# Moving the second norm to VectorE, reordering setup and lead, and giving each item of a step a round of its own

### Which function is being tuned?

```python
def attn(x):                       # x = layernorm(x)
    q, k, v = split_heads(x @ Wq + bq), split_heads(x @ Wk + bk), split_heads(x @ Wv + bv)
    scores = einsum('bhqd,bhkd->bhqk', q, k) / sqrt(16)
    scores = where(abs(i - j) <= half, scores, -1e30)   # half <= 60, computed from x and alpha
    out = einsum('bhqk,bhkd->bhqd', softmax(scores), v)
    return merge_heads(einsum('bhqd,hdk->bhqk', out, W_o)) @ Wfc + bfc

def ffn(X):                        # X = layernorm(x)
    gating = softmax(X @ Wg + bg)
    top = argsort(gating)[..., -2:]
    h = silu((X @ W1 + b1) * (X @ W3 + b3))             # for each of 8 experts
    expert_outputs = h @ W2 + b2
    return sum(gating[top] * expert_outputs[top]) @ Wf + bf

x = x + attn(layernorm(x))
x = x + ffn(layernorm(x))
```

### What does the change do?

The expert products made in setup drop from four to one (`EARLY`); four of the fourteen halves of the others are made at the end of the lead and ten in step -1. `b2 @ Wf` is made for the eight rows themselves and spread over the partitions by a later transfer, the bias row is finished in the lead, and the fills of `ks` and `v` are shared out anew between VectorE, GpSimd and ScalarE. The lead interleaves batches 0 and 1. The second norm, and the scaling of the expert weights before they are split, go from ScalarE to VectorE. Every item of a batch or an expert gets a round of its own, counted from round 0 of the batch's own step, for each engine.

```diff
--- before.py
+++ after.py
-EARLY = 4
-LATE_ROUNDS = (4, 5, 7, 10, 11, 13, 14, 15)
+EARLY = 1
+LEAD_HALVES = 4
+LATE_ROUNDS = (1, 2, 3, 4, 5, 6, 9, 10, 11, 12)
...
-V_AT, T_AT, D_AT, QK_AT, G_AT, M_AT = (0, 1), (2, 3), (4, 5), (6, 7, 8, 9), (10, 11), (6, 13)
-RANK_AT, LOGITS_AT, TURN_AT = 12, 14, 15
-STAGES = (("V", 1, V_AT), ("M", 1, M_AT), ("T", 3, T_AT), ("QK", 3, QK_AT), ("D", -1, D_AT), ("G", -1, G_AT + (LOGITS_AT, TURN_AT)),
-          ("R", -2, (RANK_AT,)))
...
+V_AT = (-9, -8)
+T_AT = (-37, -36)
+QK_AT = (-34, -33, -32, -31)
+M_AT = (-10, -3)
+D_AT = ((20, 20), (21, 21))
+G_AT = (32, 33)
+RANK_AT = (47,)
+LOGITS_AT = (34,)
+TURN_AT = (35,)
+XN_AT = (-44, -43)
+X2N_AT = (24, 25)
+HIGH_AT = (35,)
+EXP_AT = (36,)
+XL_AT = (-36, -35)
+TAKE_AT = (9, 17)
+DIVIDE_AT = (10, 18)
+TURN_BACK_AT = (11, 19)
+RESIDUAL_AT = (21, 22)
+STATS2_AT = (22, 23)
+LG_AT = (36,)
+GATES_AT = (37,)
+CHOOSE_AT = (45, 46)
+PLACE_AT = (48,)
+STATS1_AT = (-57, -53)
+LOW_AT = (34,)
+SCATTER_AT = (52, 60)
+PROMPT_AT = (47, 50)
+NOTE_AT = (47,)
+SPLIT_AT = (-34, -33, -29, -31)
+NORM2_AT = (24,)
+NORM1_AT = (-53,)
+LOAD_AT = (-4, -6, -2)
+SQUARE_AT = (4, 5, 6)
+SPREAD_AT = (7, 9)
+MAGS_AT = (12,)
+ALL_AT = (15,)
+WSCALE_AT = (17,)
+SCALE_AT = (20, 21, 22)
+LOWW_AT = (21, 23, 25)
+STACK_AT = (-28, -28, -20, -20)
+STAGE_AT = (-32, -29)
+LOADX_AT = (-74,)
+HIGHST_AT = (24,)
+LOWST_AT = (26,)
+MROW_AT = (-6, 1)
+STORE_AT = (24,)
+D_OPENS = tuple(at[0] for at in D_AT)
+STAGES = (("V", V_AT), ("M", M_AT), ("T", T_AT), ("QK", QK_AT), ("D", D_OPENS), ("G", G_AT + LOGITS_AT + TURN_AT), ("R", RANK_AT))
+
+
+def due(at, i, n, first=0):
+
+    return [(i - (p - n) // ROUNDS, k) for k, p in enumerate(at) if (p - n) % ROUNDS == 0 and first <= i - (p - n) // ROUNDS < B]
...
-    for b in range(LEAD_BATCHES):
-        order.extend(("T", b, c) for c in range(NC))
-        order.extend(("QK", b, k) for k in range(4))
+    order = [("T", 0, 0), ("T", 0, 1), ("QK", 0, 0), ("QK", 0, 1), ("T", 1, 0), ("T", 1, 1), ("QK", 0, 2), ("QK", 0, 3)]
+    order.extend(("QK", 1, k) for k in range(4))
...
+            nc.gpsimd.memset(keep["ks"][0][:], M_SCALE)
...
-            nc.gpsimd.memset(keep["ks"][1][:], M_SCALE)
-            for p in range(3):
-                nc.gpsimd.memset(keep["v"][p][:], 1.0)
...
+            act.wait_ge(s_id, 1)
+            nc.scalar.activation(keep["ks"][1][:].rearrange("p a s -> p (a s)").rearrange("p (n q) -> p n q", q=P),
+                                 ones[:, None, :].to_broadcast([P, PAIRS * S // P, P]), ACT.Copy, scale=M_SCALE)
+            for p in range(3):
+                nc.scalar.activation(keep["v"][p][:, :, :, HD:2 * HD].rearrange("p a b c -> p (a b) c"),
+                                     ones[:, None, 0:HD].to_broadcast([P, NK * H // 2, HD]), ACT.Copy)
             sigmoid_exp(1)
             for e in range(EARLY):
                 act.wait_ge(s_wf, e + 1)
-                if e >= 2:
-                    act.wait_ge(s_w2f[e % 2], 16 * (e // 2))
-                nc.scalar.activation(w2f[e % 2][:], p_w2f[:, e % 2], ACT.Copy).then_inc(s_wfc, 1)
+                nc.scalar.activation(w2f[e], p_w2f[:, e], ACT.Copy).then_inc(s_wfc, 1)
                 act.wait_ge(s_wfc, e + 1)
-                act.dma_start(io["w2f"][e], w2f[e % 2][:].rearrange("p c d -> p (c d)")).then_inc(s_w2f[e % 2], 16)
-            for p in range(2):
-                act.wait_ge(s_w2f[p], 16 * (EARLY // 2))
+                act.dma_start(io["w2f"][e], w2f[e].rearrange("p c d -> p (c d)")).then_inc(s_w2f[e], 16)
+            act.wait_ge(s_b2c, 1)
+            act.dma_start(io["b2f"], b2_out).then_inc(keep["s_b2st"], 16)
 
...
+            pe.wait_ge(s_rest, 16 * REST)
+            for a in range(NC):
+                last = nc.tensor.matmul(p_set[:, WC_BANK, D * a:D * a + D], wo_blocks[:, a, :], wfc[:, a, :], start=(a == 0), stop=True,
+                                        skip_group_check=True)
+            last.then_inc(s_wc, 1)
             pe.wait_ge(s_b2, 32)
+            for c in range(NC):
+                last = nc.tensor.matmul(p_set[0:NE, B2_BANK, 0:D], b2_t[:, c, :], wf[:, c, :], start=(c == 0), stop=(c == NC - 1))
+            last.then_inc(s_b2p, 1)
             for e in range(EARLY):
                 pe.wait_ge(s_w2[e], 16)
-                if e >= 2:
-                    pe.wait_ge(s_wfc, e - 1)
                 for k in range(KC):
                     for c in range(NC):
                         last = nc.tensor.matmul(p_w2f[:, e % 2, k, :], w2_t[e][:, c, P * k:P * k + P], wf[:, c, :],
                                                 start=(c == 0 and k % 2 == 0), stop=(c == NC - 1), skip_group_check=True)
                 last.then_inc(s_wf, 1)
-
-            pe.wait_ge(s_rest, 16 * REST)
-            for a in range(NC):
-                last = nc.tensor.matmul(p_set[:, WC_BANK, D * a:D * a + D], wo_blocks[:, a, :], wfc[:, a, :], start=(a == 0), stop=True,
-                                        skip_group_check=True)
-            last.then_inc(s_wc, 1)
-            pe.wait_ge(s_b2a, 1)
-            pe.wait_ge(s_wfc, EARLY)
-            for e in range(NE):
-                for c in range(NC):
-                    last = nc.tensor.matmul(p_w2f[:, e // KC, e % KC, :], b2_all[:, c, e, :], wf[:, c, :], start=(c == 0 and e % 2 == 0),
-                                            stop=(c == NC - 1), skip_group_check=True)
-            last.then_inc(s_b2p, 1)
-            pe.wait_ge(s_wcc, 1)
-            for a in range(NC):
-                last = nc.tensor.matmul(p_set[:, BIAS_BANK, 0:D], bv_wide[:, a, :], keep["wc"][:, a, :], start=(a == 0), stop=(a == NC - 1))
-            last.then_inc(s_bias, 1)
 
         @block.vector
...
-            nc.vector.memset(keep["ks"][0][:], M_SCALE)
...
-            dve.wait_ge(s_b2, 32)
-            nc.vector.tensor_copy(b2_all[:], b2_t[:, :, :, None].to_broadcast([P, NC, NE, P])).then_inc(s_b2a, 1)
-            dve.wait_ge(s_rest, 16 * REST)
-            nc.vector.tensor_copy(bv_wide[:], bv_cols[:, :, None].to_broadcast([P, NC, P]))
...
+            dve.wait_ge(s_b2p, 1)
+            nc.vector.tensor_copy(b2_out, p_set[0:NE, B2_BANK, 0:D]).then_inc(s_b2c, 1)
+            dve.wait_ge(s_rest, 16 * REST)
+            nc.vector.tensor_scalar(keep["bf_half"][:], keep["bf_half"][:], 0.5, None, ALU.mult)
             dve.wait_ge(s_wc, 1)
-            nc.vector.tensor_copy(keep["wc"][:].rearrange("p a d -> p (a d)"), p_set[:, WC_BANK, :]).then_inc(s_wcc, 1)
-            dve.wait_ge(s_b2p, 1)
-            nc.vector.tensor_copy(keep["b2_rows"][:], p_w2f[:].rearrange("p a k d -> p (a k) d"))
-            dve.wait_ge(s_bias, 1)
-            nc.vector.tensor_tensor(bias_left[:], p_set[:, BIAS_BANK, 0:D], bfc_row[:], ALU.add)
-            nc.vector.tensor_scalar(keep["bf_half"][:], keep["bf_half"][:], 0.5, None, ALU.mult)
-            dve.drain()
-            for part in range(3):
-                nc.vector.tensor_copy(bias_part[:], bias_left[:])
...
-            def second_norm(b):
-                act.wait_ge(s_rs2, b + 1)
-                filled(act, s_full, "G", b - 1, 1)
-                wait(act, s_lo2, b)
-                for t in range(NT):
-                    last = nc.scalar.activation(x2n[:, t, :], x2[:, t, :], ACT.Identity, bias=shift2[:, t:t + 1], scale=rs2[:, t:t + 1])
-                last.then_inc(s_x2n, 1)
...
-            def scaled_weights(e, k):
-                act.drain()
-                if k == 0:
-                    act.wait_ge(s_winv, e + 1)
-                nc.scalar.activation(w_mat[:, k, :], w_mat[:, k, :], ACT.Copy, scale=w_inv[:, k:k + 1])
-                act.drain()
+            def high_weights(e, k):
+                act.wait_ge(s_wsc, 3 * e + k + 1)
                 nc.scalar.activation(w_hi[:, k, :], w_mat[:, k, :], ACT.Copy).then_inc(s_whi, 1)
...
+            act.dma_start(bfc_row, io["bfc"].rearrange("(a n) -> a n", a=1).to_broadcast([P, D])).then_inc(s_bfc, 16)
+            for n in range(2):
+                load_late_weights(n)
+            for c in range(NC):
+                transposed_hi(0, c)
+            for part in range(2):
+                norm(1, part)
+            for k in range(2):
+                scaled_qk(0, k)
+            for c in range(NC):
+                transposed_hi(1, c)
+            for k in range(2, 4):
+                scaled_qk(0, k)
+            for n in range(2, LATE):
+                load_late_weights(n)
+            if LEAD_XN > 2:
+                for part in range(2):
+                    norm(2, part)
+            for k in range(4):
+                scaled_qk(1, k)
+            for h in range(LEAD_HALVES):
+                keep_late(h)
+            for b in range(LEAD_BATCHES + 1, LEAD_XN):
+                for part in range(2):
+                    norm(b, part)
             for i in STEPS:
...
+            def scaled_weights(e, k):
+
+                dve.drain()
```

(168 more changed lines are left out.)

341 lines of the change are left out of this document (125 added, 216 removed).

### What did one profiled run look like?

How to read it: one execution, slowest core, us unless ns; L and a number is a source line. 1 busy time by engine, 2 the same in 40 slices (tenths; PEclk the granted TensorE clock), 3 DMA queues, 4 the chain that set the end, 5 groups by cost and what they waited for, 6 DMA issues and landing times. The chain is left out here.

```text
span 1458.4 us, 47122 instructions
## 1 busy us (share of the span) xinstructions
PE 1248.3 (86%) x18189; PEld 901.9 (62%) x18205; DVE 955.5 (66%) x2145; ACT 805.1 (55%) x1480; POOL 602.8 (41%) x651
## 2 busy tenths in 40 slices
PE   4598898888888888888888742999999999999996
PEld 3355555445544555455454322888888888888885
DVE  7245676666666656675666443777777767777775
ACT  1356877667566766575655611555555445555553
POOL 3121332444436334443343533444444444544444
PEclk9799998999999989998978765999999999999998
DMA  5386463745646537445451414455664665554453
GB/s 180 117 218 164 111 178 101 200 109 139 177 125 189 140 92 207 115 116 170 114 169 56 142 62 138 61 86 106 121 119 67 126 121 68 99 93 65 62 73 45
DMA packets 210987, 176.48 MB, mean 121 GB/s; under 512 B 115450, under 2 KB 175482, under 8 KB 210826
## 3 DMA queue, kind: packets, MB, share of 16 engines
q1 hardware_dynamic: 153482, 116.86, 31.9%
q0 software_dynamic: 25728, 34.17, 13.3%
q10 hardware_dynamic: 31616, 23.19, 5.9%
HBM read 66.95 MB, written 89.89 MB: 108 GB/s over the span
## 5 line engine op out<-in xcount | busy, mean ns | idle before, releaser
L1025 DVE TENSOR_REDUCE mx<-p_max 128x4 f32<-128x496 f32 (+1 forms) x248 | 213.0, 859 | 210.1 <-PE p_max L1294 155.6
L835 ACT ACTIVATE probs<-p_exp,unscale 128x736 f32<-128x736 f32 (+1 forms) x256 | 210.2, 821 | 140.9 <-PE p_exp L1294 68.5
L1573 PE MATMUL p_h<-xt_parts,w_hi 128*128 128x256 f16 x1824 | 273.7, 273 | 4.9 <-DVE xt_parts L1660 4.4
L1719 POOL DMA_INDIRECT out<-yw,tokens x136 | 220.3, 1620 | 46.1 <-POOL tick L1718 34.6
L1573 PEld LDWEIGHTS p_h<-xt_parts,w_hi 128*128 128x128 f16 x1824 | 177.5, 98 | 28.6 <-DVE t L1664 6.3
L1664 DVE SCALAR_TENSOR_TENSOR t<-p_h,b,t 128x256 f32<-128x256 f32 x272 | 125.5, 480 | 103.3 <-ACT t L1612 92.8
L1612 ACT ACTIVATE t<-p_h,b,undo 128x256 f32<-128x256 f32 x272 | 141.9, 552 | 72.5 <-PE p_h L1573 67.2
L1329 PE MATMUL p_out<-probs,v 64*32 64x184 f32 (+1 forms) x4096 | 163.5, 345 | 18.5 <-issue 14.2
L1573 PE MATMUL p_h<-xt_parts,w_lo 128*128 128x256 f16 x912 | 174.1, 273 | 0.0
L1718 POOL TENSOR_TENSOR tick<-tick 128x1 f32<-128x1 f32 x136 | 65.3, 480 | 262.3 <-ACT yw L1629 262.3
L706 POOL TENSOR_TENSOR qk_lo<-qf,qk_hi 128x512 f16<-128x512 f32 x64 | 76.5, 1199 | 185.7 <-ACT qk_hi L819 185.7
(11 more groups left out here) (273 smaller groups left out, 2590.0 us busy)
## 6 DMA issues: line engine op xcount, KB each, us to landing
qk_dram<-qk_hi SPq DMA_DIRECT2D x128, 128.0 KB
qs<-qk_dram SPq DMA_DIRECT2D x64, 192.0 KB, 4.4
ks<-qk_dram SPq DMA_DIRECT2D x64, 192.0 KB, 4.2
x_in<-in_x SPq DMA_DIRECT2D x64, 128.0 KB, 2.4
qk_dram<-qk_lo SPq DMA_DIRECT2D x64, 128.0 KB
w_mat<-in_W ACTq DMA_DIRECT2D x32, 256.0 KB
out<-x_sb SPq DMA_DIRECT2D x64, 128.0 KB
w_split<-w_first_hi SPq DMA_DIRECT2D x24, 256.0 KB
```

What stands on the lines that cost most here:

```text
L835: nc.scalar.activation(probs[r % 3][:, :, 0:hi - lo].rearrange("p (e s) w -> p e s w", e=2), p_exp[:, :, 0:2 * WIN].rearrange("p e (s w) - ...
L1025: nc.vector.tensor_reduce(out=maxes, in_=max_buffer(r, p_max, p_exp)[:, :, 0:2 * WIN].rearrange("p e (s w) -> p e s w", s=2)[:, :, :, 0:hi ...
L1573: last = nc.tensor.matmul(p_h[:, m % KC, k, :], w[e][a][:, k, HID * c + P * m:HID * c + P * m + P], xt[:, x, c, :], start=(n == 0 and c == ...
L1719: nc.gpsimd.indirect_dma_start(out=io["out"].rearrange("b s d -> (b s) d"), out_offset=bass.IndirectOffsetOnAxis(ap=tokens[:, b, :].bitcas ...
```

### What were the times without the change?

| | before |
|---|---|
| time, median of 3 | 1461.1 us |
| the profiled execution's own time | 1460.14 us |
| its span in the profile | 1458.4 us |
| PE busy | 1248.3 us (86%) |
| PEld busy | 901.9 us (62%) |
| DVE (VectorE) busy | 955.5 us (66%) |
| ACT (ScalarE) busy | 805.1 us (55%) |
| POOL (GpSimd) busy | 602.8 us (41%) |
| DMA | 176.48 MB, mean 121 GB/s |

### Did it help?

Change in run time: +0.45%.

The change makes the kernel a little slower. The median is 1471.97 us (1462.54 to 1482.15, 34 runs) against 1465.89 us for the kernel before on the same chips (1453.72 to 1474.1, 34 runs); the ratio after to before is 1.0045, with a 95% interval of 1.0029 to 1.0061. The profiled execution took 1467.8 us, its span is 1466.1 us.

A forecast was written before the change was run, and what follows sets the result against it. TensorE's program order, with short waits on the exponentials, was taken to set the attention's pace. Setup -24, lead -9, moved expert products +5 and attention -11 summed to -39 us: 1422 us, range 1395 to 1445 us.

The forecast's parts named there:

- Setup: Before the lead: fewer expert products, no spread b2 product and moved fills end it near 28 instead of 51.5 us, about 24 sooner.
- Lead: Before the attention: VectorE waits 14.4 us for batch 1 behind batch 0's splits on GpSimd; interleaving should give back 9 us.
- moved products: Expert halves moved out of setup cost about 5 us again, in the lead and step -1.
- Rounds of their own: In the attention, fewer items in one round should shorten TensorE's waits: 0.7 us a step, 11 us in all.
- The trade between ScalarE and VectorE: In the attention, ScalarE loses 2.4 us a batch and the scaling of 24 matrices, VectorE gains somewhat less; alone worth little.
- Plain load: Rival, 0.04 for slower: norm and scaling delay row maxima, later projections delay scores; 3 us in each of 16 steps, 1481 us.
- The end of the attention: Between the attention's steps and the experts: expected to stay as it is, like the experts.
- The clock: TensorE's granted clock, 0.91 in the attention: a denser TensorE may lose part of its gain to it; no separate size.

### Why was the prediction wrong?

**The outcome.** The forecast was 1422 us, faster by more than 1%, from a gain of 24 us in setup, 9 in the lead and 11 in the attention, less 5 for the expert products that move out of setup. Measured was a kernel 0.45% slower: 1471.97 us, where 34 runs of the kernel before have 1465.89 (the sum had started from 1461.1, a median of three). The main cause is that the second norm went to VectorE in rounds 24 and 25, right behind the GpSimd operation that it waits for and ahead of row maxima that TensorE waits for. With the norm alone back on ScalarE the kernel takes 1444.37 us, ratio 0.9852 to the kernel before; with it on VectorE but in rounds 30 and 31 it takes 1454.19 us, ratio 0.9894; as the change has it, the ratio is 1.0045.

**Setup (a gain of 24 us): right.** VectorE's mask is there at 21.5 us instead of 30.2, the 32-element operation beside GpSimd's fills takes 0.23 instead of 7.44 us, and the low half-precision part `xl` of batch 0's input starts 25.6 us sooner (28.8 instead of 54.4 us). The fills on another engine, three expert products fewer and the product of `b2` without its spread did together what was expected; no run takes them apart.

**Lead (a gain of 9 us from interleaving batches 0 and 1, with some of 5 us given back for the moved products): wrong in sign.** From the first `xl` of batch 0 to the first row maximum it is 34.5 us after and 28.0 before. Interleaving did remove the wait for batch 1's norm: VectorE's 14.4 us ahead of batch 1's `xl` became 7.3. But TensorE now has the four moved halves of expert products ahead of its first window of scores, from 53.2 to 62.9 us: 9.7 us in the lead alone, where 5 were allowed for the lead and step -1 together. VectorE waits only 1.1 us for that window once its own work is done, and that work is late too. Seven instead of four expert matrices of 512 KB are loaded here, three of them issued within 2 us at 42 us with a median of 9.7 us each, and beside them the rows of batch 2 take a median of 7.4 us where they took 2.5 before. VectorE waits 13.7 us for those rows, ahead of the bias row and the first maximum. The sum had a term for the moved products, too small, and none for their transfers. In all, the first turn back of the attention output came 17.5 us sooner, where 28 were forecast for the head. No run tested this alone; it is read from the two traces.

**Rounds of their own (a gain of 11 us in the attention): right in size for the kernel, only half shown for the attention.** With the old rounds put back the ratio is 1.0105 instead of 1.0045; with the two moves undone as well, the old rounds give 0.9962 and the new 0.9892. Both put the new rounds at about 9 to 10 us. But of that the 15.5 steps of the attention show 9.6 us with the moved engines and only 0.7 with the old ones. Nor did the rounds shorten every wait: with both moves undone TensorE waits 22.6 us for the row maxima between 150 and 850 us, and 4.8 in the kernel before.

**The trade between ScalarE and VectorE ("this trade alone is worth little"): the step that failed.** It was judged by busy shares, 66% and 63%, and by time gained and lost. In fact the two moves together cost 1.5%, about 22 us (0.9892 with neither moved, 1.0045 with both). The scaling of the expert weights alone stands at 0.9852, not clear of 0.9892 by the intervals; the norm alone costs 0.7% (0.9962); and the norm on top of the scaling costs 1.9%. What ran in its place: VectorE goes through its items in order, and row maxima for which TensorE has to wait stand behind the norm. TensorE's waits on the maxima are 37.5 us as the change has it, 22.6 with both moves undone and 23.5 with the norm six rounds later. The norm needs `shift`, its offset for each row, made on GpSimd; released by it, it starts as GpSimd begins its next item. In the eight steps in which that is a 2.13 us subtraction of an expert matrix, the first pair of the norm takes 2.5 us instead of 0.73, about 8 x 1.8 = 14 us in all. Six rounds later the same operations wait 0.6 instead of 5.5 us and take 25.4 instead of 36.9 us of the engine, and the attention is 22 us shorter (707.5 instead of 729.5 for 15.5 steps). How much of the 22 is the collision, how much the wait and how much the order ahead of the maxima was not separated; 16 of them are seen in the norm's own rows. With both moves VectorE arrives 0.08 to 0.29 us after the subtraction began, in all eight steps. With the norm alone on VectorE it arrives 1.6 to 1.7 us after in six of the eight, where the pair takes 1 us or less, and 0.39 and 0.09 us after in the two where it takes 2.2 and 2.5. That fits the fact that the two moves cost more together than the sum of each.

The old rounds show the collision more strongly. With the two moves kept and all items back at their old rounds, where the four operations of the norm stand together, they take 5.79 us instead of 1.36 in six steps, and the moves cost 1.4% there too. TensorE waits 37.0 us for the norm itself there, and 6.3 with both moves undone.

The Trainium skill, "SBUF — State Buffer", section "Who interferes with whom", says that a `tensor_scalar` of VectorE can enter a mode that takes a port pair shared with GpSimd, that whoever issues first holds it for the whole instruction while the other "**fully blocks**", and that `tensor_reduce` never contends on this chip. The traces agree: 64 idle `tensor_scalar` operations had a median of 406 ns and a longest of 2265, while 64 idle reductions at the same places had 407 and 414.

**Plain load, the rival that I gave 4% with 1481 us.** It named the right path, row maxima behind the moved work, and a part of the reason. Idle reductions as long as the two moved items, on VectorE at the same rounds with ScalarE still doing the real work, take the ratio from 0.9892 to 0.9971: load at that place costs 0.8%, about half of the loss. With idle `tensor_scalar` operations instead, some of which last 1.4 to 2.6 us a pair beside GpSimd, it is 0.9996, and the real moves stand at 1.0045. With both moved and the norm late the kernel is at 0.9894 again, so ScalarE's relief may give back what the load costs, or the load may cost less at the later place; no run tells these apart.

**The end of the attention (no change forecast): 4.0 us longer.** Between the last turn back and the experts' first columns it is 51.4 instead of 47.4 us. With the norm late it is 49.4 (833.5 to 882.9), with the norm alone back on ScalarE 47.1 (830.7 to 877.8), and with the norm alone moved 51.0 (849.1 to 900.1). So it goes with the norm's move; these are single executions, and no run tests it.

**The clock is not ruled out as a part of it.** The prediction kept the upper part of its range for a lower granted clock of TensorE. The mean over the executions on record is 0.922 for the kernel before (45 executions beside the experiments), 0.917 for the changed one (36), 0.927 with the norm six rounds later (5) and 0.932 with the norm alone back on ScalarE (4). Among the 36 executions of the changed kernel a clock lower by 0.01 goes with about 9 us more. By that slope, as an estimate, the lower clock goes with 4 to 5 of the 6 us between the kernel before and the changed one, and with about 9 of the 22 us between the norm's two places. Whether waiting engines lowered the clock or the clock lengthened the times, no run shows. The comparison of the norm's two places stands either way, for nothing else was edited but one wait that keeps the old order of two loads.

**What stays open.** With the old rounds and the old engines but the new setup and lead, the ratio is only 0.9962: a head start of 13.4 us at the first turn back shrinks to 5 us by the last. Nothing isolates what takes the 8 us, and the profiled execution of the kernel before was itself 5.75 us under its median.

### What carries over to other kernels?

What a move to an engine with room to spare is worth is not read from that engine's busy share: ask where the work lands in its order, and which wait it puts ahead of the work that others wait for. An operation on VectorE that is released by GpSimd and finds VectorE idle starts as GpSimd begins its next item, so the two can collide in repeat after repeat, as in all eight weight-splitting steps here; six rounds of slack made the same move 1.5% cheaper. And a product moved out of setup takes its transfers and its matmuls with it: price both at the place that they move to.

### What did the runs show of the hardware?

A `tensor_scalar` of VectorE from SBUF to SBUF beside a GpSimd subtraction of 2.13 us lasted until about the end of that subtraction in these traces: two of 256 elements took 2.52 us when begun 0.08 us behind it, 0.95 us when begun 1.65 us behind it, and 0.73 us alone. With the four operations of the norm in one round (all items at their old rounds) they took 5.79 us instead of 1.36. I had expected a slowdown by a share, not a full stop. ScalarE, which does the same norm in 4 x 0.59 us, 1.45 times VectorE's 0.41, showed no such cases: 584 to 607 ns for all 64, in each of the four kernels that have the norm on ScalarE at the new rounds.

Load on an engine at 63% busy was not free at this place: 1.6 us a batch and 0.89 us for each of 24 matrices, 47 us of idle reductions in all, added 0.8% or about 12 us.
